# Order of copies, weight splits and factor loads in the first quarter of a mixture-of-experts attention

### What is the reference?

```python
gv = _gate(x, Wsel_v)                               # top 2 of 8 experts per head
v = jnp.einsum('bsd,bhse,hedp->bhsp', x, gv, Wv)    # 16 heads, 8 experts, 64 wide
att = jax.nn.softmax(jnp.einsum('bhsp,bhtp->bhst', q, k) / np.sqrt(P), axis=-1)
o = jnp.einsum('bhst,bhtp->bhsp', att, v)
go = _gate(x, Wsel_o)
return jnp.einsum('bhsp,bhse,hepd->bsd', o, go, Wo)
...
src = _ln(src + src2, ln1_g, ln1_b)                 # the norms' factors
```

### Which lines change?

ScalarE copies a head's sums before it rounds an output, query-key or value weight in the same step, where it copied them after. On GpSimd the splits of the first quarter's output weights 1, 2, 3 ran in the steps of heads 1, 2, 3 of the first tile; now weight 2 is split in the step of head 3 and weight 3 in the first step of the second tile. The clearing of two bias tiles goes one step later, and for the first change of quarter the split of value weight 0 goes from head 0 to head 3. The four loads of the norms' factors are queued behind the second quarter's weights.

```diff
@@ block.sync
             for h in range(QHEADS):
                 load_wo(sp, 0, h)
-            for to, name in zip(g.ff_gains, ("ln1_g", "ln1_b", "ln2_g", "ln2_b")):
-                sp.dma_start(to, io["ff_" + name].partition_broadcast(P)).then_inc(g.ff_gains_loaded, 16)
             for q in range(1, QUARTERS):
...
                     load_wo(sp, q, h)
+                if q == 1:
+                    for to, name in zip(g.ff_gains, ("ln1_g", "ln1_b", "ln2_g", "ln2_b")):
+                        sp.dma_start(to, io["ff_" + name].partition_broadcast(P)).then_inc(g.ff_gains_loaded, 16)
@@ block.gpsimd, step
-                    if first and h > 0:
-                        split_wo(pool, nc.gpsimd, 0, h)
+                    if first and h in (1, 3):
+                        split_wo(pool, nc.gpsimd, 0, (h + 1) // 2)
                     if q == 0 and t == 1 and h == 0:
+                        split_wo(pool, nc.gpsimd, 0, QHEADS - 1)
+                    if q == 0 and t == 1 and h == 1:
                         for raw in (g.ff_b1_raw, g.ff_b2_raw):
                             ins = nc.gpsimd.memset(raw, 0.0)
                         ins.then_inc(g.ff_zeroed, 1)
-                    if t == OWN - 1 and not final and h == 0:
+                    if t == OWN - 1 and not final and h == (3 if q == 0 else 0):
                         split_wv(pool, nc.gpsimd, q + 1, 0)
@@ block.scalar, step
                     if h == 1:
                         copy_attT(u)
+                    if h == 0 and not first:
+                        copy_o(u - 1, QHEADS - 1)
+                    if h > 0:
+                        copy_o(u, h - 1)
                     if t == 0 and not first:
                         act.wait_ge(out_done, n - 3)
                         round_wo(act, q, h)
...
                         round_wv(act, q + 1, h)
-                    if h == 0 and not first:
-                        copy_o(u - 1, QHEADS - 1)
-                    if h > 0:
-                        copy_o(u, h - 1)
```

### Where does the old version spend its time?

One profiled execution on the slowest core, in us unless ns is written; L12 is line 12 of the kernel. 1 busy time (PEld: TensorE's weight loads), 2 busy tenths in 40 slices (PEclk: granted clock), 3 DMA queues, 4 the chain that ended last, 5 costly groups with the idle time before them and its releaser, 6 DMA issues. The chain is left out here.

```text
span 657.2 us, 23570 instructions; the slowest of 8 cores (653.0 to 657.2 us)
## 1 busy us (share of the span) xinstructions
PE 614.9 (94%) x9729; PEld 558.1 (85%) x9729; DVE 479.3 (73%) x1010; ACT 392.9 (60%) x902; POOL 361.5 (55%) x565
## 2 busy tenths in 40 slices
PE   2899999999999999999999999998786899999996
PEld 2789899999999999999999999987684788888876
DVE  2557766776767677676777776759668999898866
ACT  2677676677676766676867767653552353535441
POOL 5564654644765546556656564426018767776442
PEclk9999999999999999999999999999899989999999
DMA  7252222322223221222221221000076334242000
GB/s 184 48 133 70 71 76 70 95 84 71 77 51 102 76 70 45 70 53 61 52 69 46 54 52 46 13 8 2 2 206 212 129 118 172 81 150 95 1 1 17
DMA packets 42538, 49.84 MB, mean 76 GB/s; under 512 B 24184, under 2 KB 27964, under 8 KB 42432
## 3 DMA queue, kind: packets, MB, share of 16 engines
q1 hardware_dynamic: 42432, 48.33, 26.5%
HBM read 45.94 MB, written 0.33 MB: 70 GB/s over the span
## 5 line engine op out<-in xcount | busy, mean ns | idle before, releaser
L558 ACT ACTIVATE xa_probs<-xa_score,xa_neg_max 128x257 f32<-128x257 f32 x256 | 107.9, 476 | 80.6 <-DVE xa_neg_max L724 80.3
L395 POOL TENSOR_TENSOR xa_ctx_lo<-xa_ctx_ring,xa_ctx_hi 128x516 fp32r<-128x516 f32 x64 | 83.0, 1298 | 97.3 <-ACT xa_ctx_hi L532 97.3
L724 DVE TENSOR_REDUCE xa_neg_max<-xa_score 128x2 f32<-128x514 f32 x128 | 87.7, 686 | 11.5 <-PE xa_score L1060 11.1
L1034 PE MATMUL xa_kbank<-xa_ctx_hi,xa_wk_hi 128*128 128x258 f32 x256 | 79.8, 312 | 2.8 <-DVE xa_kT_lo L719 1.2
L719 DVE SCALAR_TENSOR_TENSOR xa_kT_lo<-xa_kbank,xa_bk,xa_kT_hi 128x258 fp32r<-128x258 f32 x128 | 61.4, 480 | 24.7 <-ACT xa_kT_hi L545 24.6
L1034 PE MATMUL xa_kbank<-xa_ctx_hi,xa_wk_lo 128*128 128x258 f32 x256 | 72.8, 284 | 0.0
L1034 PE MATMUL xa_kbank<-xa_ctx_lo,xa_wk_hi 128*128 128x258 f32 x256 | 72.6, 284 | 0.0
L1047 PE MATMUL xa_vbank<-xa_wv_hi,xa_ctx_hi 128*128 128x256 f32 x256 | 71.9, 281 | 0.0
L1047 PE MATMUL xa_vbank<-xa_wv_hi,xa_ctx_lo 128*128 128x256 f32 x256 | 71.8, 281 | 0.0
L1047 PE MATMUL xa_vbank<-xa_wv_lo,xa_ctx_hi 128*128 128x256 f32 x256 | 71.7, 280 | 0.0
L728 DVE COPY xa_probsT<-xa_score 128x512 f32<-128x512 f32 x64 | 44.3, 692 | 32.5 <-PE xa_score L1069 32.4
(11 more groups left out here) (371 smaller groups left out, 1846.7 us busy)
## 6 DMA issues: line engine op xcount, KB each, us to landing
xa_ctx_ring<-in_ctxT SPq DMA_DIRECT2D x64, 258.0 KB, 3.0
mo_wv_raw<-in_mo_wv SPq DMA_DIRECT2D x16, 512.0 KB, 4.5
mo_wo_raw<-in_mo_wo SPq DMA_DIRECT2D x16, 512.0 KB, 4.6
xa_o_rows<-xa_o_part SPq DMA_DIRECT2D x248, 8.0 KB, 1.8
xa_v_last_rows<-v_last_dram SPq DMA_DIRECT2D x64, 34.0 KB
mo_wqk_raw<-in_mo_wqk SPq DMA_DIRECT2D x4, 512.0 KB, 5.0
mo_wv_raw<-in_ff_w SPq DMA_DIRECT2D x4, 512.0 KB, 4.1
x<-in_x SPq DMA_DIRECT2D x14, 128.0 KB, 2.7
```

Source lines behind the costliest of these rows:

```text
L395: nc.gpsimd.tensor_tensor(ctx_lo[:, n % CTX_PARTS], ctx_ring[:, n % BPT], ctx_hi[:, n % CTX_PARTS].bitcast(F32), ALU.subtract).then_inc(ct ...
L558: nc.scalar.activation(probs[:, n % 2, gr], score[:, gr, 0:KEYS], ACT.Exp, bias=neg_max[:, gr:gr + 1]).then_inc(probs_ready, 1)
L724: nc.vector.tensor_reduce(neg_max[:, 2 * c:2 * c + 2], score[:, 2 * c:2 * c + 2, 0:KEYS], AX_X, ALU.max, negate=True).then_inc(max_ready, 1)
L1034: ins = nc.tensor.matmul(kbank[c][:, 0:KEY_COLS], w[:, d, feats], part[:, n % CTX_PARTS, d], start=(k == 0), stop=(k == 5))
```

### What were the times without the change?

| what | value |
|---|---|
| median of 3 runs | 661.36 us |
| the profiled execution | 658.96 us |
| its span on the slowest core | 657.2 us |
| TensorE busy in the span | 614.9 us (94%) |
| VectorE busy | 479.3 us (73%) |
| ScalarE busy | 392.9 us (60%) |
| GpSimd busy | 361.5 us (55%) |
| GpSimd waiting for ScalarE's copied sums, 480 to 640 us | 36.5 us, 20 times |

### Did it help?

The edit hardly moved the run time (-0.33%).

The changed kernel took 656.68 us (median of 20 runs, 655.65 to 660.27); the kernel before, run in turn with it, 659.58 us (20 runs, 657.77 to 718.77). The ratio is 0.9967, 95% interval 0.9954 to 0.998: about 2.2 us faster. The ratio is that of the fast runs alone; the medians over all 20 runs lie 2.9 us apart.

The account below looks back on a forecast made before the run. VectorE's idle time in the first quarter, about 3.1 us from 492 to 508 us, was taken to bound the gain: 1.80 plus some 0.5, about 2.3 us, perhaps 3, off 660.5 us; forecast 658.0 us, range 655.0 to 661.5.

Parts of the forecast that it names:

- The prediction's own bad case: Next quarter's first value weights: if GpSimd's moved split is late, the gain is gone and the time ends at 662 us.
- VectorE idled 1.80 us, and of its 3.1 us of idle time I expect the 1.80 us and some 0.5 us more to go: First quarter, 492 to 508 us: earlier copies end VectorE's 1.80 us wait for head 0's split; about 2.3 us gained.
- perhaps 3 with less contention: First quarter: the gain of about 2.3 us could reach 3 us if VectorE and GpSimd contend less.
- GpSimd's later split of output weight 2 would bring head 2's gating forward by about 4 us: First tile: gating head 2 before the 2.38 us weight split, so TensorE, idle 1.42 us there, could run sooner.
- moving a copy cannot shorten anything once TensorE is full: From 526 to 544 us TensorE is always busy, so moving a ScalarE copy there gains nothing.
- the prediction's guess of a few tenths lost there: Later quarters: rounding of the value weights waits for the copy, costing a few tenths of a us at most.
- The way to a slower kernel: Near 528 us: GpSimd's value weight split, moved to the tile's last head, may keep TensorE waiting up to 2.4 us.

### Why the direction, the time and the range were right and the reason was not

**That the time would fall by about 2.5 us, to 658.0, in 655.0 to 661.5: right.** 656.68 us against 659.58, ratio 0.9967 (0.9954 to 0.998). That the size fits is in good part luck: 2.3 us were added up from idle time of one core, and about 1.6 us came on the others, mostly from a wait inside a busy operation, less a new wait of the same kind. The prediction's own bad case, 662 us, lay outside its range.

**The main cause.** VectorE's `mo_rest` (a step in choosing the two best experts, 128x384, two inputs in SBUF) no longer waits for GpSimd's gating and rotation: 2.45 us before, 0.55 us in the changed kernel, on every core of the two profiles. With one split of GpSimd put back beside it and all else of the change kept, it took 2.44 us again, and the time from the first tile's softmax weights to the third's went from 34.90 to 36.79 us (36.15 before the change), on the two cores at full clock. The time of the whole chip in that run, 671.09 us, is that of cores at a lower clock and does not show this. With only that value split and the clearing of the bias tiles moved, the one full-clock core with its weights in time had 34.96 us.

The page "SBUF — State Buffer" of the Trainium skill, section "Who interferes with whom", says that a VectorE instruction with two SBUF inputs contends with a GpSimd instruction that reads SBUF, not with one that only writes it. The traces agree: `mo_rest` takes 0.55 us beside two MEMSETs of GpSimd and 2.44 us beside a split.

**"VectorE idled 1.80 us, and of its 3.1 us of idle time I expect the 1.80 us and some 0.5 us more to go": the step that failed.** The idle time belonged to one core. The page of the profile and the rows read were those of the slowest core, where the query-key weights landed so late that ScalarE waited 2.59 us for them. There the idle time did go: 2.32 us of it in the first tile before, none on any core after. On the other seven cores VectorE did not idle between the first and second tile's softmax weights, and they needed 12.77 us for that stretch instead of 14.75. They had no such idle time to win: with the copies moved alone, two full-clock cores kept their 36.13 us in the first quarter. In place of idle time, the gain was hidden in the length of a busy operation, which the prediction only touched on as "perhaps 3 with less contention".

**That GpSimd's later split of output weight 2 would bring head 2's gating forward by about 4 us: half right, and of no use.** On core 0 the gating came 2.35 us sooner, counted from the first tile's softmax weights (504.42 - 492.56 before, 502.53 - 493.02 after); on core 4, where it was forecast, 4.35 us sooner (507.23 - 493.39 before, 503.93 - 494.44 after), the rest of it being the late weights. But the moved split now ran beside another two-input operation of VectorE, which grew from 0.76 to 1.79 us, so the first tile became 1.0 us longer (12.77 to 13.75). With only the output splits moved, the kernel was slower at the lower clock, ratio 1.0047 (1.0025 to 1.0068), and one VectorE operation of 0.56 us stayed 3.64 us.

**That moving a copy cannot shorten anything once TensorE is full: too strict.** With the copies alone, two full-clock cores ended the expert stage 0.5 us sooner (138.2 us against 138.7), all of it past the first quarter; the prediction's guess of a few tenths lost there had the wrong sign.

**The way to a slower kernel, TensorE waiting up to 2.4 us for the late value split: real, but smaller.** With the late split alone TensorE waited 1.2 us for it, once, on that full-clock core; in the changed kernel 1.0 us on five of the eight cores. On the other three only a weight load waited, 0.2 us: they are those that ran at the lower granted clock just then. The gain of `mo_rest` was larger.

**The sum as measured.** At full clock: +1.0 us in the first tile, -2.2 in the second, -0.2 to -0.5 in the later quarters, together about 1.6 us on a typical core (161.8 us from the first softmax weights to the end, 160.0 to 160.4 after). The measured 2.2 us lies 0.6 above; the interval of the ratio, about 1.3 to 3.0 us, holds both. A likely rest is the slowest core: in six traces with the old copy order and the early factor loads, 9 of 48 cores had VectorE idle 0.5 to 2.5 us in the first tile behind late weights; in four traces with the new copy order, none of 32, and 8 of these had the loads where they were. The times of the cores agree: at the lower clock the slowest core lay on average 1.9 us behind the median of the cores at that clock with the kernel before (64 executions, 15 of them over 2.5 us), and 1.1 us in the three kernels with the new copy order (29 executions, the largest 2.45 us). That this carries the rest at full clock is argued, not shown: there the changed kernel's slowest core still lay 0.4 to 5.1 us behind the median core, and the kernel before has no such list. Moving the loads alone was not tried.

**Where it holds.** At the lower clock (granted 0.81 through the expert stage) the changed kernel was even with the kernel before: 669.48 us, ratio 0.999 (0.9974 to 1.0006). There `mo_rest` waited only 1.10 us in the kernel before, because it arrived just after the rotation began and not in the gating ahead of it. The first tile lost 1.0 us, the second gained 1.0. What decides between the two clocks in the expert stage was not found out.

### What carries over to other kernels?

A busy operation can hold a wait: before moving work between VectorE and GpSimd, compare the length of each VectorE operation of one shape over the run, and where it varies, put GpSimd's timeline beside it. Check on a second core whether the idle time that a forecast rests on exists there; the page shows the slowest one, which may have had a late transfer of its own. And when pieces of work are moved by a microsecond, time the pieces together and at the clock that counts: here each single edit gave another phase between two engines, and three that each made the expert stage 1.5 to 2.7 us longer alone at the lower clock left it almost as it was (0.2 us longer) when taken together with the moved loads.

### What did the runs show of the hardware?

- In these traces the wait lasted to the end of a whole GpSimd operation (of one step, for the rotation): VectorE's 128x384 operations with two SBUF inputs ended 0.41 to 0.43 us after it, in every case read. VectorE's reductions (0.55 us) and its operations with one input in PSUM (0.68 us) kept their length beside GpSimd's work.
- The wait can span more than one operation. `mo_rest` waited through the rest of a gating and both steps of a rotation (2.45 us), and `mo_first_best` through a split and a gating (3.64 us); but `mo_equal` got in after one split (1.79 us), and the gating behind it then took 1.36 us instead of 1.04. Which of the two happens was not found out. The same page of the Trainium skill, section "SBUF: two separate sides", says that whoever starts first has the shared pair for its whole instruction while the other is blocked; the length of the single waits agrees, the two that passed over a second instruction go further.
- A shift of a few tenths decides it: `mo_rest` took 2.45 us when it came 0.40 us into the gating (513.10 against 512.70) and 1.10 us when it came 0.05 us into the rotation (512.84 against 512.79).
